# Value products in two halves between the score pairs, and a reordered entry to attention, in a fused four-layer kernel on eight cores

## The chip, the cores and the metric

The kernel runs on the eight cores of one Trainium2 chip. Every core runs the same program on its own data, with no exchange between them. The metric is the device time in microseconds (us) of the slowest core, as the median of the runs shown. The trace is one profiled execution, read on its slowest core (core 2), and all its times count from that core's first instruction.

## The reference, cut to what matters

Four conditioned layers act on x (2 sequences of 1024 tokens, width 256): a gated feed-forward with quantised down weights (L0), a generated low-rank adapter (L1), attention with a gated feed-forward behind it (L2), and a final normalisation (L3). The change lies in the attention of L2 and in the step from L1 to it:

```python
def _attention(x, W_q, W_k, W_v, W_o):          # 16 heads of 16
    q = split(x @ W_q.T); k = split(x @ W_k.T); v = split(x @ W_v.T)
    attn = softmax(scale * einsum('bnqd,bnkd->bnqk', q, k), axis=-1)
    o = einsum('bnqk,bnkd->bnqd', attn, v)
    return o.transpose(0, 2, 1, 3).reshape(b, l, dm) @ W_o.T
```

## The kernel before, in words

Each core owns 256 query tokens of one sequence and computes the keys and values of all 1024 tokens for itself. Every engine has its program written out by hand, in order, and engines meet through semaphores; an engine that waits holds everything behind it in its own order.

**Entry to attention.** Tokens are handled in eight tiles of 128. `project(n)` on TensorE (PE) makes the projections of a tile: n = 0, 1, 3 to 8 are the keys and values of tiles 0 to 7, and n = 2 is the queries. ScalarE (ACT) copies the high part of a key and the value out of PSUM (`projected`, L511). VectorE (DVE) then writes the key's low part (`projected_low(n)`, L787, the subtraction at L798, which raises `low_made`). `turn(n)` on PE transposes finished keys or queries, and ACT (L538) or DVE (L805) copies the result to `KS` or `QS`. `turn(3)` needs the low parts up to n = 6, which is tile 5. `input_halves(u)` on DVE (L782: a cast at L693 and a subtraction at L694 for each of two k) splits the input of the projections of a sub-block u and raises `al_made`; `project(7)` and `project(8)` need the two of u = 2. GpSimd (POOL) fills ones into `VS` (L431), then does two small steps on the last layer's rows (L435, L436, which raises `tar_made`; ACT's tanh at L625 waits for that), then scales and splits the output weights (L440 on), then, once all 20 turns are through, the weights of the last feed-forward.

**Maxima.** The softmax needs each query's maximum before the exponentials. A maxima pair (kind M, `pair`, L1196) is two score products for a pair of heads p over 512 keys, into two PSUM banks; DVE reduces each bank (L909, 64 reductions in all) and, when a pair of heads has all of its maxima, writes their minimum of negatives into the query tile (L884). A unit T transposes that query tile (L1217), and ACT copies it (L639). The eight lists `front[0]` to `front[8]` hold the units that run before the attention loop: 34 units, of pairs of heads 0 to 3. The 32 reductions of the pairs 4 to 7 run inside the loop, in the lists `steps[g][s]`. Their units rotate over three banks up to unit `LAST_GROUP`, and over bank 2 alone after it. A pair waits until both of its banks were read, and so until the first reduction of the pair ahead of it is over.

**The loop** has 4 groups g of 4 heads, with 16 steps s each: s // 4 is a block of 256 keys and s % 4 a head. At each even s, PE makes a score pair (L1384) for the exponentials e = 16g + s and e + 1, in one PSUM bank each; ACT makes each exponential (L659). In the third score position of a block (s % 4 == 3), PE multiplies the block before by its values: `weigh(J)` (L1260), 8 products that the trace counts as 16 matmuls, over two key tiles kk. It raises `pv_mm`, and the exponential of every fourth e waits for the product of two blocks back, since `PT` holds eight of them. After each group ACT copies the sums out (`out_copy`, L645), PE transposes them (kind O, L1226), DVE divides (L890, L891) and a unit W (L1222) transposes the result for the output projection. From e = `LATE_EXPS` on, the scores use six banks in place of four.

In the plan before, a maxima pair stands at the steps 3, 4, 7, 8, 11, 12 and so on to (2, 0). So PE's order in a block of the first two groups is: score pair, maxima pair, score pair, whole value product, maxima pair.

Of the kernel before, what the change touches and what calls it, by code (L numbers as in the profile page):

```python
# [26 lines left out]
KD = D // P  # L27
# [9 lines left out]
GRP = HEADS // 4  # L37
# [30 lines left out]
TURN5_BANKS = (4, 6)  # L68
LAG = 3
BESIDE = 34  # L70
LAST_GROUP = BESIDE + 2 * 16 + 7
LATE_EXPS = 40
LATE_BANKS = (0, 1, 4, 5, 6, 3)


# [22 lines left out]
def maxima(p, c, q=-1):  # L98

    return [("M", p, q, c, j) for j in range(2)]  # L100
# [7 lines left out]
def attention_plan():  # L108

    front = [maxima(p, 0, 0) + maxima(p, 0, 1) for p in range(2)]  # L110
    front += [maxima(0, c) + maxima(1, c) for c in (1, 2)]
    front.insert(3, maxima(2, 0, 0) + maxima(2, 0, 1))
    front += [turned(0) + turned(1), maxima(3, 0, 0) + maxima(3, 0, 1), maxima(2, 1) + maxima(2, 2),
              maxima(3, 1) + maxima(3, 2)]
    steps = [[[] for _ in range(16)] for _ in range(GRP)]
    pairs = [(p, c, q) for p in range(4, PAIRS) for c, q in ((0, 0), (0, 1), (1, -1), (2, -1))]
    at = 1
    for g, s, p in ((0, 7, 2), (0, 11, 3), (1, 3, 4), (1, 15, 5), (2, 7, 6), (2, 11, 7)):
        steps[g][s] += turned(p)
    for g, s in ((1, 7), (2, 5), (3, 7)):  # L120
        steps[g][s].append(("O", g - 1, 0, 0, 0))
    for p, c, q in pairs:
        steps[at // 8][2 * (at % 8) + at % 2] += maxima(p, c, q)
        at += 1
    steps[3][3].append(("W", 0, 0, 0, 0))
    return front, steps


def build(nc, xT, x, condT, smallW, upT, downT, genT, bddT, wdT, wuT, bduT, bd, bu,
          qkvT, woT, ghT, outT, outb, rows3, out):  # L130
    ctx = ExitStack()
    with ctx:
# [231 lines left out]
        def _(gp):  # L364
# [67 lines left out]


            gp.wait_ge(ld_w3, 48)
            nc.gpsimd.tensor_tensor(l3mul[:, :], w3[:, 0, :], w3[:, 0, :], ALU.mult)  # L435
            nc.gpsimd.tensor_tensor(l3add[:, :], l3add[:, :], w3[:, 2, :], ALU.add).then_inc(tar_made, 1)  # L436

# [28 lines left out]
        def _(act):  # L466
# [165 lines left out]
            def units(us):  # L632
                for kind, p, _, _, _ in us:
                    if kind == "W":
                        act.wait_ge(s1_mm, unit[0] + 1)
                        nc.scalar.activation(OH[:, p, :], PS[:, unit_bank(unit[0]), 0:OWN], ACT.Copy).then_inc(oh_made, 1)
                    if kind == "T":
                        act.wait_ge(s1_mm, unit[0] + 1)
                        nc.scalar.activation(QS[:, p, :], PS[:, unit_bank(unit[0]), 0:OWN],  # L639
                                             ACT.Copy).then_inc(s1_read[unit_bank(unit[0])], 1)  # L640
                    unit[0] += 1
# [11 lines left out]
            for g in range(GRP):  # L653
                for s in range(16):
                    e = 16 * g + s
                    act.wait_ge(s2_mm, e + 1)
                    if e % 4 == 0 and e >= PTS:
                        act.wait_ge(pv_mm, e // 4 - 1)
                    nc.scalar.activation(PT[:, e % PTS, :], PS[:, exp_bank(e), :], ACT.Exp, scale=0.25).then_inc(exp_made, 1)  # L659
                    if s == 4 and g >= 1:  # L660
                        out_copy(g - 1)
                    units(steps[g][s])
            nc.scalar.activation(warm, warm, ACT.Silu)
            out_copy(GRP - 1)
            units(final_units)
# [18 lines left out]
        def _(dve):  # L684
# [97 lines left out]
            def input_halves(u):  # L782
                for k in range(KD):
                    dve.wait_ge(a_made, KD * u + k + 1)
                    split(AH[u][:, k], AL[u][:, k], A32[u][:, k]).then_inc(al_made, 1)
# [135 lines left out]
            normed(2)  # L921
            projected_low(5)
            units(front[0][2:])
            input_halves(2)
            projected_low(6)
            units(front[1])
            projected_low(7)
            units(front[2])
# [53 lines left out]
        def _(pe):  # L982
# [263 lines left out]
                if k == KD - 1:  # L1246
                    mm.then_inc(wo_mm, 1)

            def weigh(J):

                g, I = J // 4, J % 4
                if J == 0:
                    pe.wait_ge(vs_ones, 1)
                pe.wait_ge(exp_made, 4 * J + 4)
                if I == 0 and g >= 1:
                    pe.wait_ge(o_read, g)
                for kk in range(2):
                    kt = 2 * I + kk
                    for h in range(4):
                        mm = nc.tensor.matmul(PS[32 * h:32 * h + 32, 7, 0:OWN], VS[:, kt, 4 * g + h, :],  # L1260
                                              PT[:, (4 * J + h) % PTS, OWN * kk:OWN * kk + OWN],
                                              start=(kt == 0), stop=(kt == NT - 1))
                mm.then_inc(pv_mm, 1)

            def turned_stacks(n):
                for engine in range(2):
# [59 lines left out]
            turn(2)  # L1326
            project(6)
            turn_normed(2)
            turn(3)
            turned_stacks(2)  # L1330
            units(front[1])
            turn(4)
            project(7)
            turned_stacks(3)
# [24 lines left out]
            for g in range(GRP):  # L1359
                for s in range(16):  # L1360
                    e = 16 * g + s
                    I, h = s // 4, s % 4
                    p = 2 * g + h // 2
                    if s in (0, 2):
                        t = turned_at["T", p]
                        pe.wait_ge(s1_read[unit_bank(t)], bank_uses(t))
                    if s % 2 == 0:
                        if 4 <= e < LATE_EXPS:
                            pe.wait_ge(exp_made, e - 2)
                        if e == 2:  # L1370
                            turned_stacks(len(TURNS) - 1)
                            last = max(n for n in range(BESIDE) if unit_bank(n) == 3)
                            pe.wait_ge(s1_read[3], bank_uses(last))
                        if e == LATE_EXPS:
                            for bank in (0, 1):
                                last = max(n for n in range(unit[0]) if unit_bank(n) == bank)
                                pe.wait_ge(s1_read[bank], bank_uses(last))
                        if e > LATE_EXPS:
                            pe.wait_ge(exp_made, e - 4)
                        for kk in range(2):  # L1380
                            kt = 2 * I + kk
                            for j in range(2):
                                rows = slice(SLOT * j, SLOT * j + SLOT)
                                mm = nc.tensor.matmul(PS[:, exp_bank(e + j), OWN * kk:OWN * kk + OWN],  # L1384
                                                      KS[rows, p, P * kt:P * kt + P], QS[rows, p, :],
                                                      start=True, stop=True)
                                if kk == 1:
                                    mm.then_inc(s2_mm, 1)
                    if h == 3 and 4 * g + I >= 1:
                        weigh(4 * g + I - 1)  # L1390
                    units(steps[g][s])
            weigh(4 * GRP - 1)
            residual()
# [106 lines left out]
```

## Time and profile before

| | us |
|---|---|
| median of 3 runs (234.78 to 236.35) | 234.79 |
| the profiled execution's own time | 233.29 |
| its span on core 2, the slowest (the others 225.1 to 230.9) | 231.2 |
| what lies around the span | 2.1 |

| engine | busy us | share of the span |
|---|---|---|
| PE | 195.2 | 84% |
| DVE | 137.1 | 59% |
| ACT | 106.9 | 46% |
| POOL | 56.9 | 25% |

Busy shares are means over stages with different limits. The generated weights arrive until about 80 us, the entry to attention runs from about 120 to 152.6 us, the loop's first two groups from 152.6 to 177.3 us, its last two to 198.3 us, and the last feed-forward and the normalisation to the end.

### The profile page before, as it was taken

What the parts mean: (1) busy time and instruction counts of PE and PEld (TensorE: products, weight loads), DVE (VectorE), ACT (ScalarE), POOL (GpSimd) and SP (SyncE); (2) the same over time, 40 slices, a digit from 0 to 9 for tenths busy, and PEclk for the clock granted to TensorE, in tenths of its full rate; (3) what the DMA queues carried; (4) which work ended last, traced back from release to release, by engine and by line L of the source; (5) the groups of instructions that cost most, each with busy time, mean ns of one, the idle gap of its engine ahead of it and who ended that gap; (6) DMA issues with size and microseconds to landing.
All of it is one profiled execution on the core that took longest, in us unless ns stands there. A gap on an engine that the chain in (4) does not pass through costs nothing.

```text
span 231.2 us, 3916 instructions; the slowest of 8 cores (225.1 to 231.2 us)
## 1 busy us (share of the span) xinstructions
PE 195.2 (84%) x1531; PEld 141.3 (61%) x1531; DVE 137.1 (59%) x267; ACT 106.9 (46%) x217; POOL 56.9 (25%) x59
## 2 busy tenths in 40 slices
PE   6619599999999999997988597888877797889990
PEld 6506467667766775875876355664545354459990
DVE  2504499249629393699476769877898201046554
ACT  2114452132322233348576347588777698622110
POOL 1002000002101040570134800059999200010003
PEclk9955799799999999999999889999999999999999
DMA  3999999999799997000000970000000000000001
GB/s 103 211 148 293 223 372 279 264 342 307 274 140 316 322 360 299 4 0 0 3 0 1 283 308 3 0 0 3 0 4 0 0 3 3 0 0 3 0 0 45
DMA packets 7937, 28.42 MB, mean 123 GB/s; under 512 B 1008, under 2 KB 2480, under 8 KB 5616
## 3 DMA queue, kind: packets, MB, share of 16 engines
q1 hardware_dynamic: 7920, 28.19, 41.0%
q8 instruction: 12, 0.20, 0.3%
q14 instruction: 5, 0.04, 0.1%
HBM read 27.92 MB, written 0.26 MB: 122 GB/s over the span
## 4 chain that ended last, share of the span: by engine, by line
PE 58%; DVE 15%; DMA 9%; ACT 8%; SPq 5%; issue 3%; POOL 1%; POOLq 0%; DVEq 0%
PE PS L1024 14%; PE PS L985 10%; DMA ring<-in_genT 9%; PE PS L1043 6%; DVE NM L909 6%; PE PS L1426 5%; PE PS L1196 5%; PE PS L1260 5%; ACT PT L659 4%; PE PS L1065 3%; PE PS L1161 3%; PE PS L1384 2%; SPq L333 2%; SPq L330 1%; PE PS L1055 1%
## 5 line engine op out<-in xcount | busy, mean ns | idle before, releaser
L909 DVE TENSOR_REDUCE NM<-PS 128x1 f32<-128x512 f32 (+1 forms) x64 | 40.6, 684 | 8.6 <-PE PS L1196 8.1
L659 ACT ACTIVATE PT<-PS 128x512 f32<-128x512 f32 x64 | 34.3, 632 | 7.0 <-PE PS L1384 7.0
L1024 PE MATMUL PS<-upH,HH 128*128 128x512 f32 x64 | 23.0, 443 | 9.4 <-ACT upH L547 6.9
L555 ACT ACTIVATE HID<-PS,st 128x512 f32<-128x512 f32 x16 | 10.9, 686 | 34.2 <-PE PS L1024 27.4
L379 POOL TENSOR_SCALAR st<-st 128x4 f32<-128x4 f32 (+2 forms) x8 | 1.5, 194 | 91.3 <-ACT junk L472 31.3
L813 DVE SCALAR_TENSOR_TENSOR HID<-PS,st,HID 128x512 f32<-128x512 f32 x16 | 12.0, 748 | 19.1 <-PE PS L1024 19.1
L1024 PE MATMUL PS<-upH,HL 128*128 128x512 f32 x64 | 21.7, 422 | 0.0
L1024 PE MATMUL PS<-upL,HH 128*128 128x512 f32 x64 | 21.0, 411 | 0.0
L1196 PE MATMUL PS<-KS,QS 64*128 64x256 f32 (+1 forms) x96 | 15.5, 381 | 6.5 <-DVE NM L909 5.7
L1024 PEld LDWEIGHTS PS<-upH,HH 128*128 128x128 f32 x64 | 11.5, 202 | 15.2 <-ACT upH L547 8.2
L1260 PE MATMUL PS<-PT,VS 128*32 128x256 f32 x256 | 17.1, 385 | 2.5 <-ACT PT L659 1.5
L1043 PE MATMUL PS<-ring,cond 128*32 128x256 f32 x256 | 17.1, 399 | 0.1
L1196 PEld LDWEIGHTS PS<-KS,QS 64*128 64x128 f32 x96 | 8.3, 193 | 12.9 <-issue 6.6
L1024 PEld LDWEIGHTS PS<-upL,HH 128*128 128x128 f32 x64 | 12.9, 203 | 3.5 <-DVE upL L723 0.4
L1024 PEld LDWEIGHTS PS<-upH,HL 128*128 128x128 f32 x64 | 13.0, 204 | 3.2
L1384 PE MATMUL PS<-QS,KS 64*128 64x256 f32 x128 | 13.2, 296 | 1.2 <-ACT QS L639 0.6
L1161 PE MATMUL PS<-identF,KT 128*128 128x128 f32 x64 | 9.2, 281 | 4.3 <-DVE KT L798 4.3
L1384 PEld LDWEIGHTS PS<-QS,KS 64*128 64x128 f32 x128 | 10.1, 185 | 4.3 <-issue 2.2
L538 ACT ACTIVATE KS<-PS 128x512 fp32r<-128x512 f32 x15 | 8.3, 597 | 8.8 <-PE PS L1161 8.8
L547 ACT ACTIVATE upH<-RAW 128x1024 fp32r<-128x1024 f32 x4 | 4.2, 1053 | 16.5 <-DMA RAW<-in_upT 16.5
L723 DVE TENSOR_TENSOR upL<-RAW,upH 128x1024 fp32r<-128x1024 f32 x4 | 4.9, 1226 | 11.7 <-ACT upH L547 11.7
L562 ACT ACTIVATE QTS<-PS 128x1024 bf16<-128x1024 bf16 x8 | 8.2, 1023 | 7.8 <-PE PS L1055 7.8
(198 smaller groups left out, 408.0 us busy)
## 6 DMA issues: line engine op xcount, KB each, us to landing
ring<-in_genT SPq DMA_DIRECT2D x16, 1024.0 KB, 9.2
RAW<-in_upT SPq DMA_DIRECT2D x4, 512.0 KB, 14.0
ghRaw<-in_ghT SPq DMA_DIRECT2D x4, 512.0 KB, 6.1
XTR<-in_xT SPq DMA_DIRECT2D x2, 512.0 KB, 14.0
X<-in_x SPq DMA_DIRECT2D x2, 512.0 KB, 20.6
downRaw<-in_downT SPq DMA_DIRECT2D x1, 1024.0 KB, 22.4
ooRaw<-in_outT SPq DMA_DIRECT2D x1, 1024.0 KB, 9.5
qkvRaw<-in_qkvT SPq DMA_DIRECT2D x1, 768.0 KB, 10.0
```

Of the source, the lines that this page charges most:

```text
L555: nc.scalar.activation(HID[:, t % 2, half * W:(half + 1) * W], PS[:, (2 * u) % 3, :], ACT.Gelu, scale=rs0[:, t:t + 1]).then_inc(gelu_made, 1)
L659: nc.scalar.activation(PT[:, e % PTS, :], PS[:, exp_bank(e), :], ACT.Exp, scale=0.25).then_inc(exp_made, 1)
L813: nc.vector.scalar_tensor_tensor(h, PS[:, (2 * u + 1) % 3, :], rs0[:, t:t + 1], h, ALU.mult, ALU.mult).then_inc(hid_made, 1)
L909: nc.vector.tensor_reduce(dst, src, AX.X, ALU.max, negate=True).then_inc(s1_read[bank], 1)
L985: mm = nc.tensor.matmul(dst, stationary[a], moving[b_], start=(first and n == 0), stop=(last and n == 2))
L1024: mm = nc.tensor.matmul(PS[:, n % 3, :], (HH, HL)[a][c][:, k, cols], (upH, upL)[b_][:, k, w:w + W], start=(a, b_, k) == (0, 0, 0), stop=(b ...
L1043: mm = nc.tensor.matmul(PS[32 * j:32 * j + 32, 4 + d // PIECES, 0:D], cond2[:, 32 * e:32 * e + 32], ring[:, d % RING, first:first + D], st ...
L1161: mm = nc.tensor.transpose(PS[:, bank, col:col + P], src.rearrange("p h e -> p (h e)").bitcast(F32), identF[:, :])
L1196: mm = nc.tensor.matmul(PS[:, unit_bank(n + j), cols], QS[rows, p, P * a:P * a + P], KS[rows, p, keys], start=True, stop=True)
L1260: mm = nc.tensor.matmul(PS[32 * h:32 * h + 32, 7, 0:OWN], VS[:, kt, 4 * g + h, :], PT[:, (4 * J + h) % PTS, OWN * kk:OWN * kk + OWN], star ...
L1384: mm = nc.tensor.matmul(PS[:, exp_bank(e + j), OWN * kk:OWN * kk + OWN], KS[rows, p, P * kt:P * kt + P], QS[rows, p, :], start=True, stop= ...
L1426: mm = nc.tensor.matmul(PS[:, 5 + f % 3, OWN * vg:OWN * vg + OWN], (ghH, ghL)[a][:, k, ws], (A5H, A5L)[b_][:, k, :], start=(a, b_, k) == ( ...
```

## The change

It has four parts.

- **The loop.** The value product of six of the blocks (`weigh` of 0, 1, 2, 4, 5, 6) is cut at its two key tiles: the first half stays at s % 4 == 3, the second goes behind the next block's first score pair (s % 4 == 1). The 16 maxima pairs move to the odd steps 1, 3, 5 to 15 of the first two groups, one behind each score pair and each half. The units T of the pairs 5 to 7 and the units O of the three groups move to other steps with them, bank 2 serves alone from unit 72 (was 73), and six score banks serve from e = 36 (was 40).
- **ACT's copies of the units T (and of W)** come one exponential earlier in its order.
- **Tile 5's low part.** DVE does `projected_low(6)` ahead of `input_halves(2)`; PE does `turn(3)` behind `front[1]` in place of ahead of it.
- **GpSimd** waits for both parts of `input_halves(2)` (`al_made` of 4) before its two steps on the last layer's rows, and so before all that follows there.

```diff
-LAST_GROUP = BESIDE + 2 * 16 + 7
-LATE_EXPS = 40
+LAST_GROUP = BESIDE + 2 * 16 + 6
+LATE_EXPS = 36
...
-    at = 1
-    for g, s, p in ((0, 7, 2), (0, 11, 3), (1, 3, 4), (1, 15, 5), (2, 7, 6), (2, 11, 7)):
+    for g, s, p in ((0, 7, 2), (0, 11, 3), (1, 3, 4), (1, 13, 5), (2, 1, 6), (2, 7, 7)):
         steps[g][s] += turned(p)
-    for g, s in ((1, 7), (2, 5), (3, 7)):
+    for g, s in ((1, 9), (2, 9), (3, 9)):
         steps[g][s].append(("O", g - 1, 0, 0, 0))
-    for p, c, q in pairs:
-        steps[at // 8][2 * (at % 8) + at % 2] += maxima(p, c, q)
-        at += 1
+    for n, (p, c, q) in enumerate(pairs):
+        steps[n // 8][2 * (n % 8) + 1] += maxima(p, c, q)
...
             gp.wait_ge(ld_w3, 48)
+            gp.wait_ge(al_made, 2 * KD)
...
-                    units(steps[g][s])
+                    if e + 1 < 16 * GRP:
+                        units(steps[(e + 1) // 16][(e + 1) % 16])
...
             units(front[0][2:])
+            projected_low(6)
             input_halves(2)
-            projected_low(6)
             units(front[1])
...
-            def weigh(J):
+            def halved(J):
+                return J >= 1 and J % 4 != 0 and 4 * J < LATE_EXPS
+
+            def weigh(J, halves=(0, 1)):
...
-                if I == 0 and g >= 1:
+                if I == 0 and g >= 1 and halves[0] == 0:
                     pe.wait_ge(o_read, g)
-                for kk in range(2):
+                for kk in halves:
...
-                mm.then_inc(pv_mm, 1)
+                if halves[-1] == 1:
+                    mm.then_inc(pv_mm, 1)
...
             turn_normed(2)
-            turn(3)
             turned_stacks(2)
             units(front[1])
+            turn(3)
             turn(4)
...
+                    if h == 1 and halved(4 * g + I - 1):
+                        weigh(4 * g + I - 2, (1,))
                     if h == 3 and 4 * g + I >= 1:
-                        weigh(4 * g + I - 1)
+                        weigh(4 * g + I - 1, (0,) if halved(4 * g + I) else (0, 1))
                     units(steps[g][s])
```

## Rows read from the trace of the kernel before

**Rows 1.** Busy time by stretch: engines' busy us, granted TensorE clock (PEclk), DMA.

```profile
130.00:135.00 5.00, 5.00 (x22) 3.43 (x24) 2.48 (x4) 1.67 (x3) 2.77 (x3) 0.67 1.03 360
```

**Rows 2.** The same view of PE alone over the loop's first two groups.

```profile
152.60:177.34 24.74, 20.10 (x232) 1.00 0.01 2
```

**Rows 3.** PE's timeline, entry to attention: start, us, line, operation, [idle before <-releaser].

```profile
125.81 0.60 PE L1112 MATMUL PS<-identF,XN 128*128 128x128 f32 x4
129.99 0.66 PE L1161 MATMUL PS<-identF,KT 128*128 128x128 f32 x4 [3.59 <-DVE KT L798]
```

**Rows 4.** The chain that ended last, two projections: start, us, what.

```profile
131.93 2.56 PE PS L985 x6
...
136.07 1.41 PE PS L985 x6
```

**Rows 5.** DVE's timeline, entry to attention (and one small reduction of the loop).

```profile
125.86 1.28 DVE L909 TENSOR_REDUCE NM<-PS 128x1 f32<-128x512 f32 x2
127.36 0.29 DVE L693 CAST AH<-A 128x256 fp32r<-128x256 f32 x1 [0.22 <-ACT A L507]
127.69 0.72 DVE L694 TENSOR_TENSOR AL<-A,AH 128x256 fp32r<-128x256 f32 x1
128.33 0.81 DVE L693 CAST AH<-A 128x256 fp32r<-128x256 f32 x1
...
129.52 0.42 DVE L798 TENSOR_TENSOR KT<-PS,KT 128x256 fp32r<-128x256 f32 x1
131.11 2.48 DVE L909 TENSOR_REDUCE NM<-PS 128x1 f32<-128x512 f32 x4 [1.18 <-PE PS L1196]
138.40 0.42 DVE L798 TENSOR_TENSOR KT<-PS,KT 128x256 fp32r<-128x256 f32 x1 [0.15 <-ACT VS L522]
...
160.48 0.17 DVE L884 TENSOR_REDUCE QT<-NM 128x4 fp32r<-128x12 f32 x1
```

**Rows 6.** ACT's timeline, entry to attention.

```profile
126.76 1.03 ACT L507 ACTIVATE A<-PS,VEC 128x256 f32<-128x256 f32 x2
137.50 0.60 ACT L520 ACTIVATE KT<-PS 128x512 fp32r<-128x512 f32 x1 [0.79 <-PE PS L985]
140.49 0.42 ACT L625 ACTIVATE l3add<-l3add 128x256 f32<-128x256 f32 x1
```

**Rows 7.** POOL's timeline, entry to attention.

```profile
127.44 0.69 POOL L435 TENSOR_TENSOR l3mul<-w 128x256 f32<-128x256 f32 x1
128.09 0.90 POOL L436 TENSOR_TENSOR l3add<-l3add,w 128x256 f32<-128x256 f32 x1
```

**Rows 8.** PE's timeline in the loop, about one block.

```profile
152.60 0.50 PE L1384 MATMUL PS<-QS,KS 64*128 64x256 f32 x4
...
163.72 0.50 PE L1196 MATMUL PS<-KS,QS 64*128 64x256 f32 x4
...
165.09 0.51 PE L1196 MATMUL PS<-KS,QS 64*128 64x256 f32 x4 [0.64 <-DVE NM L909]
...
165.77 1.07 PE L1260 MATMUL PS<-PT,VS 128*32 128x256 f32 x16
166.77 0.44 PE L1217 MATMUL PS<-identF,QT 128*128 128x128 f32 x2
167.14 0.50 PE L1196 MATMUL PS<-KS,QS 64*128 64x512 f32 x2
...
177.34 0.40 PE L1384 MATMUL PS<-QS,KS 64*128 64x256 f32 x4
```

**Rows 9.** The chain that ended last, the middle of that block.

```profile
164.27 0.69 DVE NM L909
```

**Rows 10.** The chain, products of the same form as the value products, earlier.

```profile
45.93 1.00 PE PS L1043 x16
...
69.10 1.86 PE PS L1043 x32
```

**Rows 11.** ACT's timeline, after the last maxima pair.

```profile
184.87 2.07 ACT L659 ACTIVATE PT<-PS 128x512 f32<-128x512 f32 x4 [0.65 <-PE PS L1384]
```

## The prediction, on record before the run

> **What bounds the kernel now.** I read the granted clock and busy time by stretch first, then each engine's timeline over the two stretches that the change touches, and the chain that ended last to see which wait decides. In the entry to attention the reader is to see PE stand still for 3.59 us ahead of `turn(3)`, released by DVE's low part of tile 5 [rows 3], and then run slowly: the granted clock is 0.67 of full between 130 and 135 us [rows 1], so part of it at 1.2 GHz, and one key projection takes 2.56 us where the next takes 1.41 [rows 4]. The cause stands on DVE: the low part at 129.52 is queued behind four steps of `input_halves(2)`, two of which took 0.72 and 0.81 us where the same cast took 0.29 just before [rows 5], and GpSimd worked on the last layer's rows at that time, from 127.44 to 128.99 [rows 7].
>
> In the loop's first two groups PE is busy 20.10 of 24.74 us at the full clock of 2.4 GHz [rows 2], so something else paces it. In the block shown [rows 8], the second maxima pair starts 1.37 us after the first and had to wait 0.64 us: it needs the first reduction of the pair ahead (start 164.27, 0.69 long, and 0.13 more to the pair at 165.09 [rows 9]). Then come a score pair, a whole value product and only then the next maxima pair, 3.05 us after the first (163.72 to 166.77), or 3.42 with a unit T between (to 167.14). Meanwhile DVE has done its four reductions and is idle. So a block costs one reduction-bound interval and one PE-bound one. The pace could be 2 x 1.37 = 2.74 per block.
>
> **The entry, part by part.** Nothing is added to or taken from the work here; only orders and one wait change.
>
> DVE's two reductions end at 125.86 + 1.28 = 127.14, and ACT has the value of tile 5 copied by about 126.9 (it starts the next step in its order at 126.76 [rows 6]). So the low part can run at once, to about 127.5. It costs `input_halves(2)` nothing but that 0.35, as ACT's source for the second half is ready at 126.76 + 1.03 = 127.8. With GpSimd held, the four steps take 2 x 0.29 + 2 x 0.42 = 1.4 us (the price of a subtraction is that of the low part, same size [rows 5]); as before they took 2.2 (127.36 to about 129.6). I take 1.4, so `al_made` stands at 128.9.
>
> PE finishes its transposes at 126.4, makes the first pair of `front[1]` at once and the second at 127.3 (its banks are read at 127.14), turns at 127.6 and 128.0, and waits from 128.4 to 129.0 for `project(7)`. That then ends at 130.4 at the full clock (1.41), or at 131.6 at the slow one (2.56); before, it ended at 131.93 + 2.56 = 134.5. I take the full clock, since in the rows the slow one follows the 3.59 us of idling and this is gone. The Trainium skill ("TensorE: Matmul & The Clock Gate", Part 1) says that the throttled rate is the default and that activity releases it, which is the same view; no run here shows the clock without the idling. The end at the slow clock is carried on below.
>
> DVE is late next. It does four reductions for `front[1]` (2.48 [rows 5]) from 128.9 to 131.4, the low part of tile 6 to 131.8 (ACT's two copies take 0.9, from 137.50 to 138.40 in rows 5 and 6, so they end at 131.3), and four reductions for `front[2]` to 134.3. PE makes the last pair of `front[2]` at 131.6, a turn, and `project(8)` from 132.3 to 133.7; ACT's copies end at 134.7. So the low part of tile 7 starts at 134.8 in place of 138.40: 3.6 us earlier. From there to the loop no order is changed and all engines move together. With a slow `project(7)` the same walk gives 135.5 (2.9), with four slow steps on DVE 135.2 to 135.5, with both 2.3. I take **3.5**, of 2.3 to 3.8.
>
> GpSimd's new wait holds it from 127.4 to 128.9. Queued behind are its two steps (0.69 and 0.90), the output weights and, far later, the feed-forward's, which wait for the last turn anyhow. ACT's tanh waits for the second step: that ends at 130.6, and ACT comes to it at 140.49 less 3.5, about 137. So the wait costs nothing; if GpSimd came 6 us later still, ACT would stand. No DMA hangs on it: SP waits for a projection that is not moved.
>
> **The loop's first two groups.** From rows 8: a maxima pair and a score pair take PE 0.68 (165.09 to 165.77), a value product 1.00, a unit T 0.37. The trace has no half product. Products of the same form take 1.00 for 16 and 1.86 for 32 [rows 10], so 0.14 is fixed and a half costs 0.43 + 0.14 = 0.57; the lower bound is a half of 1.00. I take 0.57. The Trainium skill (same page, Part 3) says that weights are loaded ahead only for rows of the array not in use, which speaks against cutting a product that uses all rows: each cut then pays a start again. By it the half is nearer 0.57, without it nearer 0.50, and the sum differs by 0.3.
>
> PE's way from pair to pair becomes 0.68 + 0.57 = 1.25, under the 1.37 that reductions and banks take, so 1.37 is the pace. With a T or O it is 1.62, 0.25 over. There are 15 intervals between 16 pairs: 15 x 1.37 = 20.55; four of them have a T or O, + 1.0; one has the whole product of block 3 and a T (0.68 + 1.00 + 0.37 = 2.05), + 0.68; DVE's small steps between pairs (0.17 each [rows 5], some four) + 0.6. That is 22.8, and with the score pairs at the ends (0.68 as the first and last score pair and maxima pair go) 23.5 from the first score pair to that of e = 32. Before, it was 177.34 - 152.60 = 24.74: **1.2** gained. The bounds: halves at 0.50 and small steps that are hidden give 22.6, a gain of 2.1; waits of ACT that I price at zero could take all of it.
>
> That price: in six blocks the first exponential waits for the second half. It is ready 0.34 + 0.57 + 0.13 = 1.04 after its score pair's start, some 0.5 later than for the scores alone. The next two exponentials take 1.04 (2.07 for four [rows 11]), so the path is 2.2 per block of 2.74, and 0.5 us of slack hides it.
>
> **The last two groups.** No maxima pair is left there. From the score pair of e = 32: half product 1.05; five exponentials and T's copy (0.4, like the 0.42 of 256 columns in rows 6) to 3.95; the copy of the sums to 4.35; a whole product and a T to 5.9; its copy and one exponential to 6.95, when e = 40 starts. Before it started 184.87 - 177.34 = 7.53 after it. That is 0.6, and the copy that stood behind e = 40 (0.4) is done already, and one O stands later. I take **1.2**, of 0.5 to 1.6.
>
> **Sum.** 3.5 + 1.2 + 1.2 = 5.9 us off the profiled 233.29, so 227.4. The profiled execution is 1.5 under the median of the runs, and by the median it is 234.79 - 5.9 = **228.9**. All ends together reach from 2.8 to 7.5 us: 232.0 to 227.3.
>
> **Rivals.**
>
> *The loop gives nothing.* The bank wait stays and the pairs bunch as before, so the change doesn't do what it says: for it, three banks for two at a time remain; against it, 1.25 under 1.37. Only the entry counts: 234.79 - 3.5 = 231.3. Chance 0.15.
>
> *The wait moves to `project(7)`.* DVE's steps stay slow or `front[1]` crowds them, and the clock still falls. For it, DVE is busy nearly all of 127.1 to 134.3 in my walk. At 1.5 in place of 3.5 the time is 230.9. Chance 0.16.
>
> *The late half makes ACT the bound.* Place: the first exponential of six blocks. It decides from 0.5 us over my path. If the half came out only behind the maxima pair (1.37 more) and took a whole product's time (0.43 more), a block would take 4.0 against 24.74 / 8 = 3.09 before: six times 0.9 lost, less 3.5 gained, 236.8. Against it: the code puts the half ahead of the pair. Chance 0.03.
>
> **How the numbers follow.** My forecast has 0.61, these three 0.15, 0.16 and 0.03; 0.05 is left for an effect that I haven't seen that takes the gain within 1% or over. A change of 1% (2.3 us) is about what a measurement can tell from none. The forecast and the first two rivals lie below 232.4, less a little at their edges: faster 0.89. The third lies within 1% mostly: the same 0.08, slower 0.03. The range takes in the bounds of the sum and both of these rivals, with 0.3 for the measurement at the lower end: 227.0 to 232.0.
>
> **What would show it.** Right: PE's wait ahead of `turn(3)` under 1 us and the clock at full from 130 to 135; the low part of tile 7 near 134.8; the casts of `input_halves(2)` at 0.29; maxima pairs 1.37 apart; e = 32's score pair 23.5 after the first; e = 40 7 us behind it. Wrong: a wait of over 2 us ahead of `project(7)`; exponentials that wait over 0.5 us in the six blocks; pairs 1.6 us apart or more where no T stands, which would mean that PE, not DVE, sets the pace.

## The result, and the profile after

| | before | after |
|---|---|---|
| median of four runs, us | 234.78 | 227.46 |
| all runs | 234.66 to 236.35 | 225.91 to 228.92 |
| the profiled execution's own time | 233.29 | 225.91 |
| its slowest core and span | core 2, 231.2 | core 1, 223.9 |
| entry to attention, the slowest core | 26.79 | 23.08 |
| loop, to the end of the last exponential | 45.66 | 43.73 |

The ratio is 0.9645, with a 95% interval of 0.9585 to 0.9704, so 226.4 us against the 234.78 of before. The run at 228.92 was disturbed on one die and is in the median but not in the ratio, and the mean spans given below leave such runs out too. The direction was forecast; the size, 5.9 us, was too small: 8.3 us by the ratio, with the forecast range (down to 227.0) missed by 0.6. The interval of the ratio stands for 225.0 to 227.8 us, so that the whole fell outside the range is within the measurement's spread. That one term of the sum, the entry, fell outside its own range is not, as its stage lengths show below.

Two stages carry the difference, and the tables below use them for every run. The **entry** goes from the transposes of the last normalised tiles (L1112) to the loop's first score pair; on core 2 before that is 125.81 to 152.60. The **loop** goes from there to the end of the last exponential. What follows takes 33.0 us in either kernel.

The windows of the kernel after on core 1 answer to [rows 1] and [rows 2]. Columns: stretch, length, then busy us of PE, PEld, DVE, ACT and POOL, granted clock, DMA share, GB/s. The first stretch is that of [rows 1], counted from the arrival at the entry.

```profile
128.30:133.30 5.00, 4.45 (x26) 2.70 (x25) 4.24 (x8) 2.34 (x5) 3.39 (x4) 1.00 0.99 338
```

The second is the same view of PE alone, from the first score pair to that of e = 32:

```profile
147.19:171.09 23.90, 20.96 (x228) 1.00 0.01 2
```

The clock is at full (2.4 GHz) where it was 0.67, and the first two groups take 23.90 us in place of 24.74.

PE's timeline of the entry, for [rows 3] and [rows 4]: start, us, operation, idle before.

```profile
124.11 0.60 PE L1112 MATMUL PS<-identF,XN 128*128 128x128 f32 x4
124.64 0.50 PE L1196 MATMUL PS<-KS,QS 64*128 64x512 f32 x2
125.59 0.49 PE L1196 MATMUL PS<-KS,QS 64*128 64x512 f32 x2 [0.45 <-DVE NM L909]
126.01 1.09 PE L1161 MATMUL PS<-identF,KT 128*128 128x128 f32 x8
127.15 0.50 PE L985 MATMUL PS<-qkvH,AH 128*128 128x512 f32 x1
...
128.42 0.39 PE L985 MATMUL PS<-qkvH,AL 128*128 128x512 f32 x1
```

DVE's timeline of the same stretch, for [rows 5]:

```profile
124.16 1.28 DVE L909 TENSOR_REDUCE NM<-PS 128x1 f32<-128x512 f32 x2
125.36 0.41 DVE L798 TENSOR_TENSOR KT<-PS,KT 128x256 fp32r<-128x256 f32 x1
125.69 0.28 DVE L693 CAST AH<-A 128x256 fp32r<-128x256 f32 x1
126.01 0.43 DVE L694 TENSOR_TENSOR AL<-A,AH 128x256 fp32r<-128x256 f32 x1
126.35 0.28 DVE L693 CAST AH<-A 128x256 fp32r<-128x256 f32 x1
126.67 0.43 DVE L694 TENSOR_TENSOR AL<-A,AH 128x256 fp32r<-128x256 f32 x1
127.01 2.48 DVE L909 TENSOR_REDUCE NM<-PS 128x1 f32<-128x512 f32 x4
...
133.06 0.42 DVE L798 TENSOR_TENSOR KT<-PS,KT 128x256 fp32r<-128x256 f32 x1 [0.50 <-ACT VS L521]
```

And POOL's, for [rows 7]:

```profile
127.24 0.61 POOL L434 TENSOR_TENSOR l3mul<-w 128x256 f32<-128x256 f32 x1 [1.47 <-DVE AL L694]
127.82 0.74 POOL L435 TENSOR_TENSOR l3add<-l3add,w 128x256 f32<-128x256 f32 x1
```

The chain that ended last, at `project(8)`, for [rows 4]:

```profile
130.73 1.41 PE PS L985 x6
```

The reader is to see that `turn(3)` and `turn(4)`, one run of eight transposes at 126.01, wait for nothing; that the casts take 0.28 again; and that `project(7)` starts on the heels of the turns at 127.15, its last matmul starting 1.27 us later, as at the full pace of the 1.41. GpSimd stood 1.47 us for its new wait. Its second step ends at 128.56, and ACT takes that result at 134.81 (the first row of ACT below, for [rows 6]), so the wait held nobody.

In the loop, PE's timeline answers to [rows 8]. L1389 is a score pair (the first row, and the last, that of e = 32), L1196 a maxima pair, L1264 a value product or, as here, a half, L1217 a unit T.

```profile
147.19 0.50 PE L1389 MATMUL PS<-QS,KS 64*128 64x256 f32 x4
...
150.14 0.50 PE L1196 MATMUL PS<-KS,QS 64*128 64x256 f32 x4 [0.56 <-DVE NM L909]
...
150.81 0.64 PE L1264 MATMUL PS<-PT,VS 128*32 128x256 f32 x8
151.38 0.44 PE L1217 MATMUL PS<-identF,QT 128*128 128x128 f32 x2
...
152.08 0.50 PE L1196 MATMUL PS<-KS,QS 64*128 64x256 f32 x4 [0.27 <-DVE NM L909]
153.43 0.51 PE L1196 MATMUL PS<-KS,QS 64*128 64x512 f32 x2
...
171.09 0.43 PE L1389 MATMUL PS<-QS,KS 64*128 64x256 f32 x4
```

DVE's timeline around that unit T, for [rows 9]:

```profile
147.96 3.98 DVE L909 TENSOR_REDUCE NM<-PS 128x1 f32<-128x512 f32 x6 [0.45 <-PE PS L1196]
...
152.59 1.29 DVE L909 TENSOR_REDUCE NM<-PS 128x2 f32<-128x512 f32 x2 [0.65 <-PE PS L1196]
```

ACT's timeline, for [rows 6] and [rows 11]:

```profile
134.81 0.42 ACT L624 ACTIVATE l3add<-l3add 128x256 f32<-128x256 f32 x1
...
156.85 2.06 ACT L658 ACTIVATE PT<-PS 128x512 f32<-128x512 f32 x4 [0.84 <-PE PS L1264]
...
172.21 0.60 ACT L658 ACTIVATE PT<-PS 128x512 f32<-128x512 f32 x1 [0.94 <-PE PS L1264]
...
176.94 0.39 ACT L638 ACTIVATE QS<-PS 128x256 fp32r<-128x256 f32 x1 [0.64 <-PE PS L1217]
...
188.86 2.06 ACT L658 ACTIVATE PT<-PS 128x512 f32<-128x512 f32 x4 [0.17 <-PE PS L1389]
```

The reductions run six in a row without a gap (3.98) until a unit T stands between two pairs. Then PE waits 0.27 for DVE, and DVE 0.65 for PE in turn: the pair ahead of the T starts at 150.14, the one behind it 1.94 later, and the next 1.35 after that. ACT waits up to 0.95 for second halves, and 0.64 for the unit T of the last pair of heads.

The first trace alone showed why the forecast was short. Before, the entry was not the same on all cores, and the slowest core was the one with the shortest:

| core | 0 | 1 | 2 | 3 | 4 | 5 | 6 | 7 |
|---|---|---|---|---|---|---|---|---|
| arrival at the entry | 122.64 | 121.56 | 125.81 | 118.45 | 123.74 | 122.45 | 123.08 | 124.09 |
| entry before | 27.08 | 28.46 | 26.79 | 28.03 | 27.13 | 28.60 | 29.08 | 28.15 |
| entry after | 23.06 | 23.08 | 23.06 | 23.08 | 23.06 | 23.06 | 23.04 | 23.08 |

Core 2 ended last because it arrived last, and I priced the entry on it alone. The mean over the cores is 27.91, and the entry after, 23.07. So the mean gain is 4.84, where the two slowest cores of the profiles differ by 3.71. Core 6 before, the longest, shows what the others had on top. Windows of its engines, in the stretch like that of [rows 1]:

```profile
128.00:133.00 5.00, 4.80 (x16) 3.45 (x17) 2.62 (x5) 1.19 (x2) 1.54 (x2) 0.50 0.99 245
```

Its PE, DVE and POOL, each from its timeline:

```profile
123.08 0.60 PE L1112 MATMUL PS<-identF,XN 128*128 128x128 f32 x4
...
128.19 1.11 PE L1161 MATMUL PS<-identF,KT 128*128 128x128 f32 x4 [4.52 <-DVE KT L798]
```

```profile
125.60 0.81 DVE L693 CAST AH<-A 128x256 fp32r<-128x256 f32 x1
126.44 1.37 DVE L694 TENSOR_TENSOR AL<-A,AH 128x256 fp32r<-128x256 f32 x1
```

```profile
126.22 1.30 POOL L440 TENSOR_TENSOR woRaw<-woRaw,alphaA 128x512 f32<-128x512 f32 x1
```

Here GpSimd had gone on to the output weights (126.22 to 127.52), and a third step of DVE took 1.37 in place of 0.43; PE stood still for 4.52 us, and the clock was at 0.50 (1.2 GHz) through the whole five us. Which cores met this third step went with a DMA: on cores 0, 2, 4 and 7 GpSimd waited 0.29 to 1.01 us for the output weights to land, and DVE's last subtraction of `input_halves(2)` took 0.42 or 0.43; on cores 1, 3, 5 and 6 they were there, and it took 1.36 or 1.37. GpSimd's step on core 2:

```profile
129.60 1.27 POOL L440 TENSOR_TENSOR woRaw<-woRaw,alphaA 128x512 f32<-128x512 f32 x1 [0.62 <-DMA woRaw<-in_woT]
```

### The profile page after: what moved, and what is told of

It is laid out like the page before. It is cut to its first block, busy times and chain, and to the rows that moved or that the text cites. A ratio compares the mean times of both kernels' runs of the same rounds, so it can differ in the third digit from the quotient of the medians.

```text
span 223.9 us, 3918 instructions; the slowest of 8 cores (218.3 to 223.9 us)
## 1 busy us (share of the span) xinstructions
PE 196.8 (88%) x1531; PEld 140.7 (63%) x1531; DVE 135.6 (61%) x267; ACT 106.2 (47%) x217; POOL 56.7 (25%) x59
## 4 chain that ended last, share of the span: by engine, by line
PE 59%; DVE 19%; DMA 8%; ACT 5%; SPq 4%; issue 2%; POOL 1%; POOLq 0%; DVEq 0%
PE PS L1024 15%; DVE NM L909 9%; DMA ring<-in_genT 8%; PE PS L985 8%; PE PS L1043 7%; PE PS L1264 5%; PE PS L1433 5%; PE PS L1196 5%; PE PS L1065 3%; ACT PT L658 3%; PE PS L1389 2%; SPq L328 2%; PE PS L1161 2%; PE PS L1055 1%; DVE st L819 1%
## 5 line engine op out<-in xcount | busy, mean ns | idle before, releaser
L658 ACT ACTIVATE PT<-PS 128x512 f32<-128x512 f32 x64 | 33.7, 615 | 5.6 <-PE PS L1264 5.1
L1264 PE MATMUL PS<-PT,VS 128*32 128x256 f32 x256 | 18.4, 387 | 3.2 <-ACT OTS L644 2.1
L1196 PE MATMUL PS<-KS,QS 64*128 64x256 f32 (+1 forms) x96 | 15.7, 374 | 5.4 <-DVE NM L909 4.4
L1043 PE MATMUL PS<-ring,cond 128*32 128x256 f32 x256 | 18.0, 415 | 0.1
L1196 PEld LDWEIGHTS PS<-KS,QS 64*128 64x128 f32 x96 | 8.3, 184 | 13.7 <-issue 9.9
L1389 PE MATMUL PS<-QS,KS 64*128 64x256 f32 x128 | 13.6, 297 | 0.2 <-issue 0.2
L1389 PEld LDWEIGHTS PS<-QS,KS 64*128 64x128 f32 x128 | 10.3, 185 | 3.8 <-issue 2.2
L1043 PEld LDWEIGHTS PS<-ring,cond 128*32 128x32 f32 x256 | 7.4, 115 | 7.1 <-issue 2.7
L1264 PEld LDWEIGHTS PS<-PT,VS 128*32 128x32 f32 x256 | 6.2, 108 | 8.3 <-ACT PT L658 4.3
L819 DVE TENSOR_REDUCE st<-HID 128x1 f32<-128x1024 f32 x8 | 9.8, 1219 | 0.2
```

The lines of the kernel that those rows point to most:

```text
L819: link(nc.vector.tensor_reduce(am, h, AX.X, ALU.max, apply_absolute_value=True))
L1043: mm = nc.tensor.matmul(PS[32 * j:32 * j + 32, 4 + d // PIECES, 0:D], cond2[:, 32 * e:32 * e + 32], ring[:, d % RING, first:first + D], st ...
L1196: mm = nc.tensor.matmul(PS[:, unit_bank(n + j), cols], QS[rows, p, P * a:P * a + P], KS[rows, p, keys], start=True, stop=True)
```

## The experiments

Single executions differ by a us or more, as the slowest core is mostly one that arrived late, and the cores of one execution arrive 4 to 9 us apart whatever the entry and loop do. So each verdict rests on the stage lengths, which repeat to 0.05 us from core to core where the clock is full. Entries are means over the eight cores.

**The parts of the entry.** Each begins from the kernel before.

```diff
# gp_only
             gp.wait_ge(ld_w3, 48)
+            gp.wait_ge(al_made, 2 * KD)
# low_only
             units(front[0][2:])
+            projected_low(6)
             input_halves(2)
-            projected_low(6)
# order_only: low_only, and
-            turn(3)
             turned_stacks(2)
             units(front[1])
+            turn(3)
# entry_all: all three
```

> The kernel before with GpSimd's new wait alone. Measured by the entry stage (from the transposes of the last normalised tiles to the first score pair of the loop: 26.8 to 29.1 us by core before, 23.06 after the change). If the queue order on DVE and PE is the cause, as predicted, the four steps of input_halves(2) run in 1.4 us but PE still stands over 2 us ahead of turn(3): the entry falls by about 1 us on the core that lost least and the cores come closer together, 25.5 to 27. If GpSimd's steps beside DVE are the main cause, it falls to under 24.5.

> The kernel before with tile 5's low part first on DVE alone. If the order is the cause: PE stands about 1 us ahead of turn(3), then again ahead of project(7), since input_halves(2) is still slowed by GpSimd: entry 24 to 25.5. If GpSimd's steps are the main cause: over 26.

> The kernel before with both orders (low part first on DVE, turn(3) behind front[1] on PE), without GpSimd's wait. Order theory: 23.5 to 24.5, differing by core with what GpSimd's multiplication meets. Rival (GpSimd main cause): over 25.

> The kernel before with all three parts of the entry and the loop as before. If the stages add: entry 23.06 on all cores, loop (first score pair to last exponential) 45.66 as before, and a time of 229.5 to 230.5, which is the change less the loop's 1.93. If the earlier entry shifts something in the loop (GpSimd's feed-forward splits, banks), the loop differs from 45.66 by more than 0.2.

| | entry | gain | loop | time |
|---|---|---|---|---|
| before | 27.91 | | 45.66 | 233.56 (median of 7) |
| gp_only | 26.07 | 1.84 | 45.67 | 232.34 (of 2) |
| low_only | 24.37 | 3.54 | 45.66 | 231.72 |
| order_only | 24.74 | 3.17 | 45.66 | 229.4 |
| entry_all | 23.06 | 4.85 | 45.67 | 229.26 (of 4) |

The entry as a whole gives 4.85 us and leaves the loop as it was. `entry_all` has a ratio of 0.9813 to the kernel before (0.9732 to 0.9894). The low part ahead is the largest piece, GpSimd's wait gives 1.84 by itself, and the two overlap by about half a us. `gp_only` and `low_only` lie where the order as the cause put them (25.5 to 27, 24 to 25.5); `order_only` lies between its two ranges (23.5 to 24.5, and over 25). With `low_only` and `order_only` the cores still differ (23.88, 24.85 or 25.8) as the clock or a GpSimd step catches them or not; only with the orders and GpSimd's wait together do all cores agree. In `order_only` PE's wait has moved to `project(7)`, where it is 0.86 to 1.92 us long, for DVE's split input.

`gp_only` tells the clock from the rest. Ahead of the turn its cores 0 and 2 have DVE steps of the same lengths and the same idle time on PE. First core 0's PE timeline:

```profile
126.03 1.11 PE L1162 MATMUL PS<-identF,KT 128*128 128x128 f32 x4 [2.76 <-DVE KT L799]
...
129.56 0.63 PE L986 MATMUL PS<-qkvL,AH 128*128 128x512 f32 x1
```

and core 2's:

```profile
128.43 0.66 PE L1162 MATMUL PS<-identF,KT 128*128 128x128 f32 x4 [2.77 <-DVE KT L799]
...
130.41 0.39 PE L986 MATMUL PS<-qkvL,AH 128*128 128x512 f32 x1
```

On core 0 the turn takes 1.11 and a projection matmul 0.63; on core 2 they take 0.66 and 0.39. Entry 27.33 against 24.76: the slow clock costs 2.57 us.

**The clock by itself.** The gap ahead of `turn(3)` is filled, in the kernel before, with 14 products into a bank that nobody reads then. Nothing comes earlier by that.

```diff
             turn_normed(2)
+            pe.wait_ge(low_made, 6)
+            for _ in range(14):
+                nc.tensor.matmul(PS[:, 5, :], qkvH[:, 0, 0:P], qkvH[:, 0, 0:W], start=True, stop=True)
             turn(3)
```

> The kernel before with 14 matmuls added, whose result nobody reads, where PE stood still ahead of turn(3) (some 3 us of 3.6 to 4.5). If the idling lets the clock fall and the slow clock is part of what the entry cost, the granted clock stays at full in that stretch and the entry falls by 1.1 to 2 us by core, to 25.5 to 27, with less spread between the cores. If the clock cost nothing that is waited for, the entry stays at 26.8 to 29.1.

Core 6's PE timeline:

```profile
123.41 3.47 PE L1331 MATMUL PS<-qkvH 128*128 128x512 f32 x14
128.21 0.66 PE L1161 MATMUL PS<-identF,KT 128*128 128x128 f32 x4 [1.33 <-DVE KT L798]
...
130.18 0.39 PE L985 MATMUL PS<-qkvL,AH 128*128 128x512 f32 x1
```

The matmuls behind the gap have their full pace, and the entry is 26.38 in the mean (25.57 to 26.56 on seven cores, 28.10 on core 4, whose clock fell later: 0.62 from 138 to 142 us). So 1.53 us came back, though `turn(3)` still waited for the same low part, and about a third of the entry's loss was the clock. At the full clock the entry took 26.5 on the four other cores that met GpSimd's third step and 25.6 on the three that did not, so that step costs about 1 us by itself. Time 233.66, against 234.24 beside it, one run each.

**GpSimd's wait, from the other side**, and PE's move. Both begin from the changed kernel.

```diff
# no_gp
-            gp.wait_ge(al_made, 2 * KD)
# no_turn_move
             turn_normed(2)
+            turn(3)
             turned_stacks(2)
             units(front[1])
-            turn(3)
```

> The changed kernel without GpSimd's new wait. If the parts are independent of the loop: entry as with both orders alone, 23.9 to 25.8 by core, and the loop stays at 43.73. If GpSimd's wait also serves the loop (the weight splits come at another time), the loop differs by over 0.2.

> The changed kernel with turn(3) back ahead of front[1] on PE; the low part first on DVE and GpSimd's wait stay. Alone on top of the low part, PE's move gained nothing (24.37 without it, 24.74 with it, means over the cores). If it is without effect here too, the entry stays within 0.3 of 23.06. If it works once GpSimd is out of DVE's way (front[1] then fills PE while DVE splits), the entry is 0.8 to 1.5 longer.

Without the wait the entry is 24.57 (23.87 to 25.77), 1.50 longer than 23.07, with the loop at 43.73 as before: time 226.18, one run. With `turn(3)` back in its place the entry is 23.11, 0.04 longer, time 227.82. Core 5's PE timeline shows why:

```profile
127.80 0.66 PE L1161 MATMUL PS<-identF,KT 128*128 128x128 f32 x4 [1.12 <-DVE KT L798]
```

PE then stands for 1.12 us ahead of the turn and the clock stays full. `project(7)` starts 3.38 us after the arrival in place of 3.04, but DVE's reductions stand between, and the low part of tile 7 comes 8.95 us after the arrival in both. PE's move is worth nothing here.

**Whole products in the new order.** From the changed kernel:

```diff
-                return J >= 1 and J % 4 != 0 and 4 * J < LATE_EXPS
+                return False
```

> The changed kernel with all value products whole (in the third score position), the maxima pairs staying at the odd steps. Cadence theory: every second pair has a whole product ahead of it (0.68 + 1.00 = 1.68 on PE, over 1.35) and every other one none, so the six cut blocks lose about 0.3 each, some 1.5 to 2 us of the loop: 45.2 to 45.7. Rival (the gain comes from the pairs' earlier start and places, not from the cut): the loop stays within 0.5 of 43.73.

The loop takes 44.64, 0.91 more than 43.73 and between the two ranges expected; time 228.7. From the first score pair to that of e = 32 it takes 25.49 against 23.90, so there the cut gives 1.59, as the cadence had it. Behind it, 19.15 stands against 19.83: from that score pair on the cut loses 0.68, as the exponential of e = 32 waits for a second half (the 0.94 at 172.21 above).

**What a unit T costs.** Two more units T of a query tile that is turned already, at the odd steps 5 and 9:

```diff
-LAST_GROUP = BESIDE + 2 * 16 + 6
+LAST_GROUP = BESIDE + 2 * 16 + 8
-    for g, s, p in ((0, 7, 2), (0, 11, 3), (1, 3, 4), (1, 13, 5), (2, 1, 6), (2, 7, 7)):
+    for g, s, p in ((0, 5, 2), (0, 7, 2), (0, 9, 2), (0, 11, 3), (1, 3, 4), (1, 13, 5), (2, 1, 6), (2, 7, 7)):
```

> The changed kernel with the unit T of pair 2 made three times in place of once, the two extra ones ahead of the maxima pairs at steps (0, 5) and (0, 9). Bank theory: a unit T takes one of the three banks, so the pair behind it has to wait for both reductions of the pair ahead, 0.6 us each: from the first score pair to that of e = 32 it takes 25.1 in place of 23.90. Time theory, as in the prediction: a T costs PE 0.37, which is over the 1.37 by 0.25 where a half product stands and by nothing at (0, 5) where none stands: 24.2.

PE's timeline, one added unit and the pair behind it (the pair ahead of it starts at 150.60):

```profile
151.32 0.44 PE L1217 MATMUL PS<-identF,QT 128*128 128x128 f32 x2
...
152.54 0.50 PE L1196 MATMUL PS<-KS,QS 64*128 64x256 f32 x4 [0.78 <-DVE NM L909]
```

The unit takes 0.4 of PE and the next pair still waits 0.78 behind it, which the time of the unit can't explain. The way to e = 32 is 25.05, 1.15 more for two units. That is the price that follows if the unit's bank is what counts: units rotate over three banks, so a pair behind a pair reuses one bank of it and waits for its first reduction, while a pair behind a pair and a T reuses both and waits for both reductions. On six cores the loop grew to 44.87, on cores 4 and 5 to 45.66: there the granted clock was 0.84 to 0.87 over the loop's first twelve us, and 1.00 on the others. Time 228.88.

**Waiting for the two banks apart.** If so, such a pair may make all products of its first bank, and wait for the second bank only ahead of that bank's own:

```diff
-                for m in (n, n + 1):
-                    if bank_uses(m) >= 2:
-                        pe.wait_ge(s1_read[unit_bank(m)], bank_uses(m) - 1)
...
+                order = [(a, j) for j in range(2) for a in parts] if apart else [(a, j) for a in parts for j in range(2)]
+                waited = []
+                for a, j in order:
+                    for m in (n + j,) if apart else (n, n + 1):
+                        if m not in waited:
+                            waited.append(m)
+                            if bank_uses(m) >= 2:
+                                pe.wait_ge(s1_read[unit_bank(m)], bank_uses(m) - 1)
...
-                            pair(n, p, q, c)
+                            pair(n, p, q, c, n >= BESIDE and m > 0)
```

> The changed kernel where a maxima pair that follows a T or O makes its first score product as soon as one bank is free, and waits for the second bank only ahead of the second product. Bank theory: DVE gets its next reduction without the 0.65 us of idling, five times: from the first score pair to that of e = 32 it takes 21.8 to 22.8 in place of 23.90. Rival: PE's own time (0.10 more for two products one after the other in place of side by side) paces these intervals: over 23.6.

PE's timeline, such a pair (the pair ahead starts at 151.20) and the next:

```profile
152.81 0.63 PE L1199 MATMUL PS<-KS,QS 64*128 64x256 f32 x3
...
154.29 0.49 PE L1199 MATMUL PS<-KS,QS 64*128 64x512 f32 x2
```

The interval falls from 1.94 to 1.61, but the next grows from 1.35 to 1.48, as the second bank comes later: 3.09 for two in place of 3.29. The way to e = 32 is 23.22, the loop 43.03, 0.70 less; time 226.3. With `more_turns` that shows the bank as the cause. The edit takes back 0.68 us up to e = 32 where I expected 1.1 to 2.1, as the next interval gives a part back.

**Two smaller orders**, from the changed kernel: ACT's copies back behind their old exponentials, and the unit T of the pair 7 two steps earlier, ahead of the whole product that it waited behind. `apart_turn7` is the latter and `apart`.

```diff
# late_copy
-                    if e + 1 < 16 * GRP:
-                        units(steps[(e + 1) // 16][(e + 1) % 16])
+                    units(steps[g][s])
# turn7_early
-    ... (2, 1, 6), (2, 7, 7)):
+    ... (2, 1, 6), (2, 5, 7)):
```

> The changed kernel with ACT's copies of the units T and W one exponential later, as before the change. If the earlier copy helps: the exponentials or scores that need a T wait longer and the loop is over 44.0 in place of 43.73. If it costs (ACT then waits for a T that PE makes only behind a whole product, 0.64 us once): 43.1 to 43.5. If it does neither: within 0.15 of 43.73.

> The changed kernel with the unit T of pair 7 at step (2, 5) in place of (2, 7), so ahead of the whole product that waits for ACT's copy of the sums. If ACT's idle 0.64 us there is on the path, the loop falls to about 43.1. If something else is late next, it stays within 0.15 of 43.73.

> Both of the last two edits. If they add: the loop falls by the sum of the two, to some 41.4 to 42.4, and the time to 0.5 to 1 per cent under the changed kernel's. If ACT, whose exponentials and copies fill the last two groups, takes the gain back: the loop stays over 42.8.

The loop takes 43.57 with `late_copy` (0.16 less: the earlier copies cost a little), 43.26 with `turn7_early` (0.47 less) and 42.55 with `apart_turn7` (1.18 less, the sum of 0.47 and 0.70; the 41.4 to 42.4 expected was missed, as the two parts gave less than forecast). Times 226.24, 225.63 and 226.24; the last is a median of four (225.67 to 226.84) with 233.84 of before beside it, a ratio of 0.9699 (0.9636 to 0.9763).

**The changed kernel again, and the best version.** `apart_more` is `apart_turn7` with ACT's copies late and the product ahead of e = 32 whole:

```diff
...
-                    if e + 1 < 16 * GRP:
-                        units(steps[(e + 1) // 16][(e + 1) % 16])
+                    units(steps[g][s])
...
-                return J >= 1 and J % 4 != 0 and 4 * J < LATE_EXPS
+                return J >= 1 and J % 4 != 0 and J < 7
```

> The changed kernel once more, beside the kernel before on one chip. By the stages it is 4.84 (entry, mean over the cores) and 1.93 (loop) shorter, so a ratio of 0.971. If the first comparison's 0.9645 was the change alone and not in part the spread of what comes ahead of it, the ratio is under 0.967.

> The changed kernel with pairs apart behind a T or O, T of pair 7 at (2, 5), ACT's copies one exponential later, and the value product ahead of e = 32 whole. If the single effects add: loop 42.55 less 0.16 and some 0.3, so 42.0 to 42.3, and 1.4 to 1.7 us under the changed kernel run beside it. If the later copies and the whole product take from what the other two gave: over 42.55.

| on one chip | median | ratio to before | entry | loop |
|---|---|---|---|---|
| before | 234.42 | | | |
| the changed kernel | 226.94 | 0.9678 (0.9617 to 0.9739) | 23.07 | 43.74 |
| `apart_more` | 224.73 | 0.9616 (0.9556 to 0.9677) | 23.07 | 42.15 |

The stages repeat. The changed kernel's ratio, 0.9678, lies between the 0.971 that the stages give and the 0.967 that would have spoken for the change alone, so a part of the 8.3 us of the first comparison was the spread of what comes ahead. The new version takes 1.59 us more off the loop, as its parts had forecast. The intervals of the two ratios overlap, but the mean span over all cores is 220.53 against 222.35, and that difference of 1.82 is near the loop's. Against `apart_turn7`, the score pair of e = 32 comes 0.43 later (23.65 against 23.22) and what is behind it is 0.82 shorter (18.51 against 19.33). If the later copies give their 0.16 here too, leaving the last of the six products whole is worth 0.24 net, and not the whole 0.68.

## Why the prediction was short

**The step that failed** is the one on the entry, "I take **3.5**, of 2.3 to 3.8". On core 2, from whose rows it was worked out, the low part of tile 7 came 12.59 us after the arrival. In the profile after (core 1) it comes 8.95 after it, so 3.64 earlier, as forecast (3.6), and the entry is 3.71 shorter. But the time is that of the slowest of eight cores, the other seven had lost more, and the change takes that from all. The runs measured 4.84 in the mean. With the slow clock of some and DVE's longer steps of others gone, the spread of the entry is gone too. In the comparison with `after_again` the mean span of all cores fell by 6.77 us (229.12 to 222.35), which is 4.84 of the entry and 1.93 of the loop; the mean of the slowest cores fell by 7.43 (232.01 to 224.58), so 0.66 more, which I put down to the spread without a run that shows it. Against my 5.9 that is 1.34 more in the entry, 0.47 less in the loop, and this 0.66. In the profiled pair the 7.3 us are 3.71 of the entry, 1.93 of the loop and 1.70 that the slowest core arrived earlier, which the change does not touch.

**The reasons in the entry** held. PE's wait ahead of `turn(3)` went, the clock was at full, the casts took 0.28 (0.29 forecast), and the low part ahead and GpSimd's wait each count. Two were not in my sum. I priced the slow clock inside the one 3.5 rather than by itself; `fill_gap` gives 1.53 in the mean and the two cores of `gp_only` 2.57. What the prediction cites of the Trainium skill ("TensorE: Matmul & The Clock Gate", Part 1: the throttled rate is the default and activity releases it) agrees with `fill_gap`, where products without a use brought core 6's turn from 1.11 to 0.66. And GpSimd's conflict was larger than core 2's two steps, as core 6 shows with 1.37 beside 1.30, about 1 us of the entry. The Trainium skill ("SBUF — State Buffer", "SBUF: two separate sides") says that DVE and GpSimd share a port pair as an exclusive lock, which a DVE step with two SBUF inputs wants against a GpSimd step that reads SBUF, and the one that comes second blocks until the other is done. The trace agrees: that subtraction has two such inputs, started 0.22 after GpSimd's step and ended 0.29 after it, while the four reductions from PSUM took 2.48 beside GpSimd's steps (127.01 above) as they did in [rows 5]. PE's move of `turn(3)` changed nothing (0.04).

**The loop's first two groups** gave 0.84 of 1.2 (23.90, forecast 23.5). Pairs without a T or O between are 1.34 apart in the mean (forecast 1.37), the next work starts 0.57 after the half product (0.57, so each cut does pay a start again), and the interval of the whole product and a T is 2.03 (2.05). What was mis-sized is the "with a T or O it is 1.62, 0.25 over": the four measured 1.94 to 1.99, 0.6 over. I counted PE's time for the unit and left out its bank; `more_turns` and `apart` show the bank. The small steps of DVE, 0.6 in my sum, mostly did not show, which hid nearly half of the error.

**The last two groups** gave 1.09 of 1.2, in part by luck. The exponential of e = 40 starts 6.61 after the score pair of e = 32, where I had 6.95, so 0.92 came up to there against 0.6 forecast, and 0.16 behind it against the other 0.6. Wrong was "0.5 us of slack hides it": the first exponentials of the six cut blocks wait 0.63 to 0.95 us, over the 0.5 that the prediction names as a sign against it. Ahead of e = 32 that lies beside the pairs' pace, but e = 32 itself has no pairs behind it, and there it shows: 0.68 from its score pair on by `whole`, and 0.24 net by `apart_more`, as the cut also brings that score pair forward.

**The rivals.** That the loop gives nothing is out (1.93). That the wait moves to `project(7)` is out for the change: no wait there, full clock. Without GpSimd's wait it is what happens (0.86 to 1.92 us in `order_only`). That the late half makes ACT the bound is there in kind, at one place only, for about 0.24 us net.

## What to carry to other kernels

A stall that is read on the slowest core of eight need not be the largest: look at the same stage on all cores before pricing it, since the slowest core may be slow from elsewhere, and a fix that makes all cores equal gains more, over many executions, than the one core shows. Where units rotate over a few buffers, count what an odd unit does to the rotation and not its time alone: here a unit of 0.37 us cost 0.6. A cut that hides a wait while another engine sets the pace shows it again where that engine has stopped; leave the last one whole (0.24 us here).

## What was not expected of the hardware

- With the same idle time of 2.76 and 2.77 us on PE in one execution, the granted clock fell on one core and not on the other. The cost was 2.57 us. In `order_only` it was 0.50 on core 3 behind an idle time of 1.81 us ahead of `project(7)`, and 1.00 on core 0 behind one of 1.92.
- GpSimd's steps on two SBUF inputs stretch DVE's steps in SBUF from 0.29 to 0.81 (cast) and from 0.43 to 0.72 or 1.37 (subtraction), and not its reductions from PSUM (four in 2.48 either way). With GpSimd held, the cast takes 0.28 or 0.29 and the subtraction 0.42 or 0.43 in `gp_only` and in the changed kernel.
- The cores arrive at the entry between 118 and 127.5 us with the same program and no exchange between them, so a change of a few tenths in one stage is read from the stage and not from the time.
